# Packets of up to 16 KB instead of 8 KB for the weight copies of an attention and mixture-of-experts kernel

**Profiler page.** How to read it: one execution, slowest core, us unless ns; L and a number is a source line. 1 busy time by engine, 2 the same in 40 slices (tenths; PEclk the granted TensorE clock), 3 DMA queues, 4 the chain that set the end, 5 groups by cost and what they waited for, 6 DMA issues and landing times.

```text
span 2504.9 us, 37693 instructions; the slowest of 8 cores (2438.5 to 2504.9 us)
## 1 busy us (share of the span) xinstructions
PE 2290.5 (91%) x13390; PEld 1144.5 (46%) x13390; DVE 851.3 (34%) x2114; ACT 736.0 (29%) x1410; POOL 531.7 (21%) x572
## 2 busy tenths in 40 slices
PE   4889999999999789999899989989979997999996
PEld 2445545545554434444444444444434443444443
DVE  3436667667678844374111011001101110111110
ACT  4544444444444411202222212211212121212221
POOL 0000000000000000111133342333423342334410
PEclk9999999999999889999999999999989998999998
DMA  8997888877789688849996999998899889979997
GB/s 202 196 134 104 114 124 107 117 122 108 110 126 138 151 178 172 182 81 157 223 200 124 205 181 215 187 204 205 153 205 208 191 150 206 206 166 161 216 206 173
DMA packets 97586, 413.74 MB, mean 165 GB/s; under 512 B 30464, under 2 KB 30720, under 8 KB 63616
## 3 DMA queue, kind: packets, MB, share of 16 engines
q0 software_dynamic: 91216, 373.56, 82.9%
q1 hardware_dynamic: 6192, 37.78, 4.9%
HBM read 824.48 MB, written 142.61 MB: 386 GB/s over the span
## 4 chain that ended last, share of the span: by engine, by line
PE 70%; DMA 19%; DVE 4%; issue 3%; ACT 1%; another core or an unknown queue 1%; POOL 1%; DVEq 0%; ACTq 0%; POOLq 0%; SPq 0%
PE psA L1063 23%; PE psD L1098 13%; PE psP L496 9%; PE psP L487 8%; DMA xg<-xln,tokx 5%; DMA ring<-wgu,iGU 5%; PE psW L352 4%; DMA wvb<-wv 4%; PE psP L478 3%; DMA wdr<-wdb,iD 3%; PE psPV L538 2%; PE psPT L527 2%; PE psS L513 2%; PE psT L1086 1%; DMA out<-yb 1%
## 5 line engine op out<-in xcount | busy, mean ns | idle before, releaser
L1063 PE MATMUL psA<-ring,XT 128*128 128x512 bf16 x3840 | 851.9, 382 | 9.6 <-DMA ring<-wgu,iGU 9.2
L1063 PEld LDWEIGHTS psA<-ring,XT 128*128 128x128 bf16 x3840 | 375.5, 98 | 457.0 <-issue 23.5
L1098 PE MATMUL psD<-wdr,hb 128*128 128x512 bf16 x1920 | 437.6, 388 | 41.2 <-ACT hb L1179 23.4
L1098 PEld LDWEIGHTS psD<-wdr,hb 128*128 128x128 bf16 x1920 | 188.2, 100 | 269.9 <-issue 64.2
L975 POOL DMA_INDIRECT ring<-wgu,iGU x206 | 205.4, 997 | 482.0 <-PE psA L1063 386.6
L1479 DVE COPY XT<-psT 128x1024 bf16<-128x1024 bf16 x104 | 67.6, 685 | 688.0 <-PE psT L1086 685.6
L496 PE MATMUL psP<-wvb,ln1T 128*128 128x512 bf16 x1024 | 243.5, 393 | 32.6 <-DMA wvb<-wv 32.6
L728 ACT ACTIVATE psb<-psS,st_at 128x512 bf16<-128x512 f32 (+1 forms) x320 | 205.2, 643 | 229.7 <-DVE st_at L593 225.3
L1473 DVE TENSOR_TENSOR hb<-psA,hb 128x512 bf16<-128x512 f32 x120 | 82.4, 690 | 486.0 <-PE psA L1063 467.9
L1173 ACT ACTIVATE hb<-psA,cst 128x512 bf16<-128x512 f32 x120 | 82.5, 687 | 537.4 <-PE psA L1063 530.2
L487 PE MATMUL psP<-ln1T,wkb 128*128 128x512 bf16 x1024 | 235.7, 384 | 0.0
(11 more groups left out here) (192 smaller groups left out, 1714.9 us busy)
## 6 DMA issues: line engine op xcount, KB each, us to landing
wdb<-wd POOLq DMA_DIRECT2D x64, 1024.0 KB, 23.8
xsl<-xkv SPq DMA_DIRECT2D x16, 1024.0 KB, 14.2
wvb<-wv POOLq DMA_DIRECT2D x4, 2048.0 KB, 21.7
wkb<-wk POOLq DMA_DIRECT2D x16, 512.0 KB, 7.6
wqb<-wq POOLq DMA_DIRECT2D x16, 512.0 KB, 16.9
x_res<-xkv SPq DMA_DIRECT2D x8, 1024.0 KB, 26.6
out<-x_res SPq DMA_DIRECT2D x8, 1024.0 KB, 8.3
ring<-sgu POOLq DMA_DIRECT2D x16, 512.0 KB
```

The lines of the kernel that those rows point to most:

```text
L1063: mm = pe.matmul(psA[k % 4][:], XT[:, J % 8, ct, :], ring[q % NQ][:, ct, :], start=(ct == 0), stop=(ct == NCT - 1))
L1098: mm = pe.matmul(psD[d % 2][:], hb[J % 8][:, ic * 128:(ic + 1) * 128], wdr[co][:, ic, :], start=(ic == 0), stop=(ic == 7))
```

**Old kernel.**

| | us |
|---|---|
| median of 3 runs | 2512.15 (2509.03 to 2548.41) |
| profiled execution, its own time | 2506.5 |
| its span, slowest core (core 6) | 2504.9 |
| spans of the 8 cores | 2438.5 to 2504.9 |
| busy: PE, DVE, ACT, POOL | 2290.5, 851.3, 736.0, 531.7 |

**Reference program.**

```python
def reference(x, Wq, bq, Wk, bk, Wv, bv, Wo, bo, gate_w, expert_bias, w_gate, w_up, w_down, sw_gate, sw_up, sw_down):
    # x: 4 x 2048 x 2048 f32; 16 heads of 128; 16 experts, I = 1024, top 4
    h = layernorm(x)
    q, k, v = h @ Wq + bq, h @ Wk + bk, h @ Wv + bv              # by head
    y = softmax(q @ k.T * 128 ** -0.5 + causal) @ v
    x = x + (y @ Wo + bo)
    h = layernorm(x)
    scores = sigmoid(h @ gate_w.T)
    idx = top_k(scores + expert_bias, 4)
    w = scores[idx] / sum(scores[idx])
    routed = sum(w[e] * (silu(h @ w_gate[e].T) * (h @ w_up[e].T)) @ w_down[e].T for e in idx)
    shared = (silu(h @ sw_gate.T) * (h @ sw_up.T)) @ sw_down.T
    return x + routed + shared
```

**Modification.**

`MDL` is the bound that each of these copies is given for the bytes a packet reads. Rows of 16 KB or more in HBM are affected: the down weights (16 KB a row, both routed and shared), the value weights (32 KB a row) and the output weights (32 KB a row, 28 KB in one copy). Rows of the query and key weights have 8 KB, those of the shared gate and up weights too. The write side has half the bytes, as f32 becomes bf16. Indirect copies and those of SyncE carry no bound.

```diff
@@ -23,7 +23,7 @@
 TOPK = 4
 EPS = 1e-5
 SCALE = float(HD) ** -0.5
-MDL = 8192
+MDL = 16384
 
 UA, UB, UC = 10, 6, 10
 NU = UA + UB + UC
```

**After the run.** Change in run time: +0.57%.

Over ten executions of each, the median rose from 2511.57 to 2528.07 us. The ratio of the times is 1.0057, with a 95% interval of 1.0032 to 1.0082: slower by 8 to 21 us, clear of noise and under 2%.

What follows compares the result with a forecast made beforehand. It took TensorE to bound the half in question, with DMA engines also busy 0.81 to 0.89. Gains of 6.5 us (value copies) and 1 us (hand-over) were stated as about -7 us from 2512: 2506 us, 8 in 10 between 2490 and 2522.

Steps and rivals of the forecast that it cites:

- the hand-over at 1 us of gain: Hand-over from attention to output product: faster output weights and larger shares against the residual's loads nearly cancel, 1 us gained.
- The value weights: Attention's four value weight copies: about 7% shorter each, 6.5 us off 92.2 us of chain, 32.6 us at most.
- the forecast's sum: Whole kernel: 6.5 us from value copies and 1 us at the hand-over, stated as about -7 us from 2512.
- the strongest rival: X slice copy (19.8 us) and hand-over (17.4 us) each a half longer: 19 us added, less some gain, 2525 us; no chance given.

**Why the prediction was wrong.**

The main cause: the kernel is slower because the doubled packets of the weight copies took DMA turns from the residual's loads at the hand-over from attention to the output product. (The residual is the layer's input, loaded there in eight copies by SyncE's queue and added to the output product; GpSimd's queue carries the weights.) The two queues alternate one packet each. Before, 181 weight packets passed for 177 packets of the residual's queue in 10 us, the data packets reading 8 KB on either side; after, 120 for 119, with 16 KB against 8 KB. The residual's rate fell from 1.25 to 0.84 MB in 10 us, its last load landed 66.6 us after its issue instead of 52.7, and TensorE waited 24.7 us for the first residual addition instead of 10.7. With only the five weight copies at that place (the last of the output weights and four blocks of down weights) put back to 8 KB the ratio to the kernel before was 0.9988 (0.9974 to 1.0001); with only these five raised to 16 KB the kernel took 2530 us against 2516; with the weights untouched and the residual's packets halved it took 2528 to 2534 us.

The step that failed: the forecast put the hand-over at 1 us of gain, because faster output weights and a smaller share for the residual's loads would nearly cancel. They can't cancel, as two copies that both must land are judged by the later one. Before the change the output weights landed 11.6 us ahead of the residual (890.7 and 902.3 us on the slowest core), and TensorE's wait of 10.7 us there was for the residual's addition. So a gain of the first was worth nothing and a loss of the second counted in full. In place of 1 us of gain it measured 14.0 us of loss on the slowest cores of the two profiles, 13.4 us as the mean of the four cores that reach this place last.

The value weights: larger packets were to shorten their four copies by about 7%, 6.5 us on the chain, as an estimate of a packet's fixed cost. The chain shows 6.2 us (92.2 to 86.0), but that the figure came true is luck, as the saving is not one of a fixed cost on every copy. The last two copies, during which the other queue moved nothing, gained 0.4 us of 38.8 together; 1.8 us came from the second, and 4.0 of the 6.2 us from the first, which runs beside the loads of the x slices (the input again, loaded at the start of attention by SyncE's queue to be normalised). There the x slices' queue moved 4.55 MB in 29.3 us before and 3.29 MB in 25.4 us after, less for each us. No run separates a packet's fixed cost from the turns. The wait for the value weights fell from 26.8 to 19.8 us in the mean of eight cores. But the sum left out who paid: the wait for the rows normalised from the x slices rose from 25.2 to 32.3 us in the mean. The first output product starts at 881.9 us in both kernels on the four late cores: there what the value weights won, the x slices lost. That this too goes by turns fits the rates; no run changes this place alone. With only the hand-over put back to 8 KB these two means are 19.1 and 33.2 us, and the time is that of the kernel before.

The terms of the forecast's sum, 6.5 and 1 us, give 7.5 us and so about 2504.6 us from 2512.15; it was stated as about 7 us and 2506 us. That slip decides nothing.

That the time could end on the other side, by larger packets holding the engines against the x slices and the residual's loads, was named as the strongest rival, with 2525 us, and its mechanism is the one that the runs bear out. It was sized by a guess (each copy a half longer), which gave 9.9 us for an x slice and 8.7 us for the hand-over. The x slice's piece of the chain grew by 9.5 us, but that was won back; the hand-over's piece grew by 80%, from 17.4 to 31.5 us. A sum of bytes would have come nearer, as an estimate: with equal packets the 8 MB of residual end when 8 MB of weights are read as well, 16 MB in all; at two to one they end when all 12 MB of weights are, 20 MB in all, 1.25 times as late. The landing measured 66.6/52.7 = 1.26 times. So close a match is partly luck, as such a sum needs the state of both queues. With only the four down-weight blocks at 16 KB it gave 66 us where 57.5 to 59.1 us were measured, because 6.4 of the 8.4 million bytes of residual were already through when the blocks came up.

The mean end of the four late cores moved by more than the hand-over, from 2497.9 to 2516.1 us, 18.2 us against 13.4. At the first routed tokens the difference is still 13.9 us (1212.3 and 1226.2 us), so the other 4 to 5 us lie in the routed experts, which the change does not touch; no run here shows whether they follow from the later start or are scatter between cores.

**What to carry to other kernels.**

Where two DMA queues are both full, packet size sets who gets the bandwidth: doubling the packets of one queue about halved what the other moved for each byte of the first (from 0.84 to 0.43 bytes), at about the same total rate (2.7 and 2.8 MB read in 10 us here). So size packets queue against queue, by which transfer is waited for last. Before you raise a bound for a whole family of copies, look at each place where they overlap another queue's loads: here 71 of 76 copies together cost nothing that could be measured, and five made the loss.

**What the runs showed that was not expected.**

How exact the turns are: in stretches of 10 us with both queues full the counts differ by at most a few per cent (181 to 177, 120 to 119, 226 to 232), for packets of 4, 8 or 16 KB read, and with a cast in one queue only. The completion records of 4 bytes count as turns: without them the residual's queue has 153, 103 and 222 packets. Time on an engine follows the bytes read more nearly than those written. At equal 8 KB reads the weight queue, writing half as much, holds 53.5% of the engines' time and the residual's 47.0%; at two to one, with about as many bytes written on either side, 66.3% and 34.4%.

And a packet of twice the size saves little by itself here: the last three value copies, with nothing in SyncE's queue beside them, went from 24.0, 19.4 and 19.4 us to 22.2, 19.3 and 19.1 us.
